# Turned tiles in pairs over four PSUM banks, magic numbers by matmuls of 512 columns, and a new order of loads and steps

### What is the reference?

```
x = x + tanh(g_xattn) * (gelu_tanh(layernorm(x) @ ctx.T) @ ctx)          # ctx: 256 x 512 per batch
x = x + tanh(g_ffn)  * lowprec(gelu(lowprec(layernorm(x), w_fc, b_fc)), w_proj, b_proj)
# lowprec(x, w, b): both operands rounded in blocks of 32 along K:
#   e = floor(log2(max|v|)); scale = 2**(e - 3); q = round(v / scale) * scale;  then q_x @ q_w.T + b
# x: 32 x 256 x 512, w_fc: 2048 x 512, w_proj: 512 x 2048, all float32
```

### Which lines change?

Turned tiles are counted in groups of one or two: the ring has four banks (two taken from the results of `mix`, which keep two), and one ScalarE copy moves both tiles of a pair. The magic numbers of a turned tile are added and subtracted by one matmul of 512 columns each, with the identity repeated four times, where there were four of 128 columns each. The first `magnitudes` of a group of tokens are taken four hidden tiles at once. VectorE combines the two halves of the partitions by a maximum on 64 partitions and one copy, where there were two copies and a maximum. Loads, and the steps of TensorE, ScalarE and VectorE, are in a new order; the diff shows them.

```diff
@@
 FC_RING = 4
+MIX_RING = 2
+TURN_RING = 4
 WARM = (20, 36, 8, 20)
@@
-TURNS = ([("xn", n) for n in range(0, 4)] + [("fc", 0), ("xn", 4), ("fc", 1)] + [("xn", n) for n in range(5, 8)]
-         + [("xq", 0), ("xq", 1), ("fc", 2), ("fc", 3), ("xq", 2), ("fc", 4), ("fc", 5), ("xq", 3)]
-         + [("fc", n) for n in range(6, 11)] + [("xq", 4)] + [("fc", n) for n in range(11, 16)]
-         + [("xq", n) for n in range(5, 8)])
-TURN = {step: n for n, step in enumerate(TURNS)}
+TURNS = [("xn", 0, 1), ("xn", 1, 1), ("xn", 2, 2), ("xn", 4, 2), ("fc", 0, 2), ("xq", 0, 2), ("xn", 6, 2),
+         ("fc", 2, 2), ("fc", 4, 2), ("fc", 6, 2), ("fc", 8, 2), ("xq", 2, 2), ("xq", 4, 2), ("fc", 10, 2),
+         ("fc", 12, 2), ("fc", 14, 2), ("xq", 6, 2)]
+TURN = {(kind, first + j): n for n, (kind, first, count) in enumerate(TURNS) for j in range(count)}
+TURN_BANK = [sum(count for _, _, count in TURNS[:n]) for n in range(len(TURNS))]
@@
         pexp = sb("pexp", [P, D], BF16)
-        pother = sb("pother", [P, D], BF16)
         pstep = sb("pstep", [P, D], BF16)
...
         hexp = sb("hexp", [P, TOK], BF16)
-        hother = sb("hother", [P, TOK], BF16)
         hstep = sb("hstep", [P, TOK], BF16)
...
         ps_h = psum("ps_h", [P, 2, TOK], F32)
-        ps_o = psum("ps_o", [P, GT, D], F32)
-        ps_t = psum("ps_t", [P, RING, KT, P], F32)
+        ps_o = psum("ps_o", [P, MIX_RING, D], F32)
+        ps_t = psum("ps_t", [P, TURN_RING, KT, P], F32)
@@
+            if m < MIX_RING:
+                return ps_o[:, m, :]
             if m < GT:
-                return ps_o[:, m, :]
+                return ps_t[:, m].rearrange("p k n -> p (k n)")
             n = m - GT
@@
             load_x(1)
+            load_x(3)
+            load_x(2)
             load_cols(0)
-            load_x(2)
-            load_x(3)
+            load_x(4)
             load_rows(0)
+            load_x(5)
+            load_cols(1)
             load_fc(0)
-            load_x(4)
-            load_x(5)
-            load_fc(1)
-            load_cols(1)
+            load_rows(1)
             load_x(6)
             load_x(7)
+            load_fc(1)
             load_cols(2)
-            load_rows(1)
+            load_fc(2)
+            load_rows(2)
+            load_fc(3)
             load_proj(0)
+            load_cols(3)
             load_proj(1)
-            load_fc(2)
-            load_cols(3)
-            load_fc(3)
-            load_rows(2)
+            load_biases()
+            load_rows(3)
+            load_proj(2)
             load_fc(4)
-            load_proj(2)
-            load_rows(3)
             load_proj(3)
-            load_biases()
             for m in range(GT):
@@
                 place = TURN[kind, n]
-                if place >= RING:
-                    pe.wait_ge(copied, place - RING + 1)
+                _, first, count = TURNS[place]
+                bank = (TURN_BANK[place] + n - first) % TURN_RING
+                users = [p for p in range(place) if (bank - TURN_BANK[p]) % TURN_RING < TURNS[p][2]]
+                if users:
+                    pe.wait_ge(copied, users[-1] + 1)
                 if kind == "xn":
...
                     for k in range(KT):
-                        mm = pe.transpose(ps_t[:, place % RING, k, :], xn[:, n % (RING * MB), k * P:(k + 1) * P], eye[:])
+                        mm = pe.transpose(ps_t[:, bank, k, :], xn[:, n % (RING * MB), k * P:(k + 1) * P], eye[:])
                 else:
@@
                     magic = magic.rearrange("p r q -> p (r q)")
+                    whole = ps_t[:, bank]
                     for k in range(KT):
-                        out = ps_t[:, place % RING, k, :]
-                        pe.matmul(out, src[:, k * P:(k + 1) * P], eye[:], is_transpose=True, start=True, stop=False)
-                        pe.matmul(out, magic, eye16[:], start=False, stop=False)
-                        mm = pe.matmul(out, magic, minus16[:], start=False, stop=True)
-                mm.then_inc(turned, 1)
+                        pe.matmul(whole[:, k, :], src[:, k * P:(k + 1) * P], eye[:], is_transpose=True, start=(k == 0), stop=False)
+                    pe.matmul(whole, magic, eye16[:].unsqueeze(1).broadcast_to([P, KT, P]), start=False, stop=False)
+                    mm = pe.matmul(whole, magic, minus16[:].unsqueeze(1).broadcast_to([P, KT, P]), start=False, stop=True)
+                if n == first + count - 1:
+                    mm.then_inc(turned, 1)
@@
                 pe.wait_ge(rows_in[b], 16)
-                if b >= RING:
-                    pe.wait_ge(x2_ready, m - RING * MB + 1)
+                if m >= MIX_RING:
+                    pe.wait_ge(x2_ready, m - MIX_RING + 1)
                 for c in range(FT):
-                    mm = pe.matmul(ps_o[:, m % (RING * MB), :], act1[:, b, c, m % MB * P:(m % MB + 1) * P],
+                    mm = pe.matmul(ps_o[:, m % MIX_RING, :], act1[:, b, c, m % MB * P:(m % MB + 1) * P],
                                    rows[:, b, c, :], start=(c == 0), stop=(c == FT - 1))
@@
-                if m < GT:
-                    pe.wait_ge(x2_ready, GT + m + 1)
+                if m < MIX_RING:
+                    pe.wait_ge(x2_ready, MT - MIX_RING + m + 1)
+                elif m < GT:
+                    pe.wait_ge(copied, len(TURNS))
                 else:
@@
             scores(0)
+            turn("xn", 2)
+            turn("xn", 3)
             mix(0)
-            turn("xn", 2)
             mix(1)
-            turn("xn", 3)
-            turn("fc", 0)
             scores(1)
             turn("xn", 4)
-            turn("fc", 1)
             turn("xn", 5)
...
             mix(3)
-            turn("xn", 6)
-            turn("xn", 7)
+            turn("fc", 0)
+            turn("fc", 1)
             scores(2)
...
             turn("xq", 1)
+            mix(4)
+            mix(5)
+            turn("xn", 6)
+            turn("xn", 7)
+            for n in range(2, 6):
+                turn("fc", n)
             scores(3)
-            turn("fc", 2)
-            turn("fc", 3)
-            mix(4)
+            for n in range(6, 10):
+                turn("fc", n)
             turn("xq", 2)
-            mix(5)
-            turn("fc", 4)
-            turn("fc", 5)
             turn("xq", 3)
             mix(6)
+            mix(7)
             fc(0, 0)
-            mix(7)
             fc(0, 1)
-            turn("fc", 6)
+            turn("xq", 4)
+            turn("xq", 5)
             fc(0, 2)
             fc(0, 3)
-            turn("fc", 7)
-            fc(0, 4)
-            fc(0, 5)
-            turn("fc", 8)
-            fc(0, 6)
-            turn("fc", 9)
-            fc(0, 7)
             turn("fc", 10)
-            turn("xq", 4)
-            fc(0, 8)
             turn("fc", 11)
+            for n in range(4, 9):
+                fc(0, n)
+            turn("fc", 12)
+            turn("fc", 13)
             fc(0, 9)
-            turn("fc", 12)
-            fc(0, 10)
-            turn("fc", 13)
-            fc(0, 11)
-            fc(0, 12)
             turn("fc", 14)
             turn("fc", 15)
-            fc(0, 13)
-            fc(0, 14)
-            fc(0, 15)
-            turn("xq", 5)
+            for n in range(10, 16):
+                fc(0, n)
             turn("xq", 6)
             turn("xq", 7)
-            for n in range(0, 15):
+            for n in range(0, 13):
                 fc(1, n)
             project(0, 0)
+            fc(1, 13)
+            fc(1, 14)
             fc(1, 15)
@@
             def copy(kind, n):
                 place = TURN[kind, n]
+                count, bank = TURNS[place][2], TURN_BANK[place] % TURN_RING
                 act.wait_ge(turned, place + 1)
...
                         act.wait_ge(s_ready, b - RING + 1)
-                    dst, src = xnT[:, b % RING, :, m * P:(m + 1) * P], ps_t[:, place % RING]
+                    dst = xnT[:, b % RING, :, m * P:(m + count) * P]
                 else:
-                    dst, src = (fcT if kind == "fc" else xqT)[:, :, n * P:(n + 1) * P], ps_t[:, place % RING]
-                nc.scalar.copy(dst, src).then_inc(copied, 1)
+                    dst = (fcT if kind == "fc" else xqT)[:, :, n * P:(n + count) * P]
+                nc.scalar.copy(dst.rearrange("p k (c n) -> p c k n", c=count), ps_t[:, bank:bank + count]).then_inc(copied, 1)
@@
                                      ACT.Abs).then_inc(habs_ready, 1)
+            def magnitudes_four(g, c):
+                n = NC * g + c
+                if n >= RING:
+                    act.wait_ge(habs_used, n - RING + 1)
+                if n == 0:
+                    act.wait_ge(o_ready, MT)
+                act.wait_ge(gelu_done, HT * g + HC * (c + 1))
+                nc.scalar.activation(habs[:, n % RING], upper(hid[g][:, HC * c:HC * (c + 1), :]), ACT.Abs).then_inc(habs_ready, 2)
@@
             gelu1(0)
+            copy("xn", 2)
+            norm1(2)
             magnitudes_fc(0)
-            copy("xn", 2)
```

(137 more changed lines are left out.)

### What did one profiled run look like?

One profiled execution on the slowest core, in us unless ns is written; L12 is line 12 of the kernel. 1 busy time (PEld: TensorE's weight loads), 2 busy tenths in 40 slices (PEclk: granted clock), 3 DMA queues, 4 the chain that ended last, 5 costly groups with the idle time before them and its releaser, 6 DMA issues.

```text
span 126.4 us, 2016 instructions; the slowest of 8 cores (123.7 to 126.4 us)
## 1 busy us (share of the span) xinstructions
PE 116.9 (93%) x750; PEld 75.2 (60%) x758; DVE 105.5 (83%) x178; ACT 83.7 (66%) x116; POOL 18.7 (15%) x44
## 2 busy tenths in 40 slices
PE   4999799999969999999999999699999999999950
PEld 4999449857858666466687658344444444444420
DVE  1615289969599959999999999999999999999980
ACT  4511427799898979998999999699995704300000
POOL 2312004800300005343400000000000001900000
PEclk9999999999999999999999999999999999999999
DMA  3799999999999999149699200000000000987045
GB/s 127 165 289 318 240 355 343 331 342 344 337 344 335 307 361 179 31 75 201 119 201 320 91 0 0 5 0 0 0 0 0 0 0 3 102 114 124 0 169 163
DMA packets 6686, 20.33 MB, mean 161 GB/s; under 512 B 788, under 2 KB 788, under 8 KB 5780
## 3 DMA queue, kind: packets, MB, share of 16 engines
q1 hardware_dynamic: 5040, 17.05, 42.0%
q0 software_dynamic: 1632, 3.15, 15.7%
q10 hardware_dynamic: 4, 0.00, 0.0%
HBM read 14.95 MB, written 3.15 MB: 143 GB/s over the span
## 4 chain that ended last, share of the span: by engine, by line
PE 58%; DMA 18%; ACT 11%; SPq 8%; issue 2%; DVE 1%; DVEq 1%; ACTq 0%
DMA fc_raw<-w_fc_dram 18%; PE ps_h L399 12%; PE ps_o L413 11%; PE ps_o L381 6%; PE ps_t L399 5%; PE ps_h L413 5%; PE ps_t L413 5%; PE ps_t L357 5%; SPq L206 4%; ACT habs L584 3%; PE ps_h L370 3%; ACT hid L568 3%; PE ps_t L359 2%; PE ps_t L358 2%; ACT fcT L541 2%
## 5 line engine op out<-in xcount | busy, mean ns | idle before, releaser
L399 PE MATMUL ps_h<-xqT,fcT 128*128 128x512 bf16 x90 | 22.5, 379 | 1.4 <-ACT xqT L541 1.0
L928 DVE TENSOR_TENSOR hq<-hid,hinv 128x1024 int16<-128x1024 f32 (+2 forms) x13 | 19.1, 1466 | 0.1
L584 ACT ACTIVATE habs<-hid 128x1024 bf16<-128x1024 bf16 x16 | 16.9, 1074 | 0.3
L568 ACT ACTIVATE hid<-ps_h,fc_bias 128x512 f32<-128x512 f32 x24 | 15.9, 698 | 1.3 <-PE ps_h L399 1.3
L381 PE MATMUL ps_o<-ctx,act 128*128 128x512 f32 x32 | 15.2, 601 | 0.7 <-ACT act L552 0.7
L370 PE MATMUL ps_h<-norm,ctx 128*128 128x256 f32 x64 | 14.7, 382 | 1.1 <-ACT xqT L541 1.1
L399 PEld LDWEIGHTS ps_h<-xqT,fcT 128*128 128x128 bf16 x96 | 8.8, 98 | 11.1 <-ACT xqT L541 1.7
L357 PE MATMUL ps_t<-eye,fc_raw 128*128 128x128 f32 x64 | 15.1, 278 | 0.0
L413 PE MATMUL ps_o<-projT,hq 128*128 128x512 bf16 x63 | 14.1, 379 | 0.1
L358 PE MATMUL ps_t<-eye,fcmagic 128*128 128x128 bf16 x64 | 14.0, 219 | 0.0
L359 PE MATMUL ps_t<-minus,fcmagic 128*128 128x128 bf16 x64 | 14.0, 219 | 0.0
(11 more groups left out here) (87 smaller groups left out, 217.1 us busy)
## 6 DMA issues: line engine op xcount, KB each, us to landing
fc_raw<-w_fc_dram SPq DMA_DIRECT2D x3, 1024.0 KB, 23.1
x<-x_dram SPq DMA_DIRECT2D x8, 256.0 KB, 9.6
ctx<-cols_dram SPq DMA_DIRECT2D x4, 512.0 KB, 13.9
ctx<-rows_dram SPq DMA_DIRECT2D x4, 512.0 KB, 19.2
proj_front<-w_proj_dram SPq DMA_DIRECT2D x2, 1024.0 KB, 19.5
proj_tail<-w_proj_dram SPq DMA_DIRECT2D x2, 1024.0 KB, 29.3
x<-y_bias POOLq DMA_DIRECT2D x2, 1024.0 KB, 8.6
out_dram<-x SPq DMA_DIRECT2D x8, 256.0 KB, 4.3
```

What stands on the lines that cost most here:

```text
L399: mm = pe.matmul(hidden_bank(g, t), fcT[:, k, t * P:(t + 1) * P], xqT[:, k, TOK * g:TOK * (g + 1)], start=(k == 0), stop=(k == KT - 1))
L568: nc.scalar.activation(hid[g][:, t, :], hidden_bank(g, t), ACT.Gelu, bias=fc_bias[:, t:t + 1]).then_inc(gelu_done, 1)
L584: nc.scalar.activation(habs[:, c % RING, 2 * k:2 * k + 2, :], upper(hid[g][:, t:t + 2, :]), ACT.Abs).then_inc(habs_ready, 1)
L928: nc.vector.tensor_tensor(hq[g][:, at, tok].bitcast(I16), hid[g][:, at, tok], hinv[:, tok].unsqueeze(1).broadcast_to([P, end - t, tok.stop ...
```

### How long did it take before?

| | |
|---|---|
| time, median of 2 runs | 127.97 us (127.82 to 128.12) |
| profiled execution, its own time / span | 128.16 us / 126.4 us |
| TensorE (PE) busy | 116.9 us, 93% |
| VectorE (DVE) busy | 105.5 us, 83% |
| ScalarE (ACT) busy | 83.7 us, 66% |
| DMA read from HBM | 14.95 MB |
| copies of turned tiles (fcT, 128x512) | 591 ns each |
| magnitudes (128x1024) | 1074 ns each |

### What was predicted before the run?

TensorE and VectorE together were taken to set the end. The walk brought fc(1) about 1.5 us forward, the magics added 0.2: gain 1.7 us, 127.97 - 1.7 = 126.3 us, range 124.2 to 128.2.

### Faster or slower?

Change in run time: +0.75%.

| | before | after |
|---|---|---|
| time, median of the comparison | 127.74 us | 128.46 us |
| ratio after/before, 95% interval | | 1.0075 [1.0053, 1.0096] |
| spans of the eight cores, profiled execution | 123.7 to 126.4 us | 125.2 to 127.9 us |
| ScalarE busy | 83.7 us | 82.6 us |
| VectorE busy | 105.5 us | 104.5 us |

The change made the kernel 0.75% slower; the ratio leaves out executions in which some cores ran at a lowered clock (up to 148 us), the medians keep them. ScalarE and VectorE had about 1 us less to do, TensorE about the same. Both profiled executions took longer than the median of their kernel (128.16 and 129.65 us), and the slowest core of the second one, core 4, is late from its start: its first gelu1 stands at 15.99 us of the span, that of the others at 13.95 to 14.58.

What follows compares the result with a forecast made beforehand.

Steps and rivals of the forecast that it cites:

- the walk through the new order: New order walked with the profiled durations: fc(1) about 1.5 us sooner, hidden rounding about 2.2; the smaller sets the end.
- What bounds the end: From first fc(1) matmul to last projection, TensorE and VectorE have no hole; TensorE can't end sooner unless VectorE does.
- TensorE's waits in front: In the first 50 us, earlier fc loads and turns ahead of mix close some 1.0 us of TensorE's waits.
- ScalarE's saving: Joined copies save about 0.12 us per pair, 1.8 for 15; joined magnitudes some 1.2; matters only where TensorE waits.
- VectorE and the magics: Fewer VectorE copies at hidden scales and projection halves save about 1 us; wide magics on TensorE at most about 0.5.
- The loads: Ahead of fc: earlier fc loads, with turns ahead of mix, close some 1.0 us of TensorE's waits.
- The strongest way to a slower kernel: With two result banks mix(4) waits for VectorE's late residuals; fc(0) starts some 2 us later than walked, giving 128.5 us.

### Why was the prediction wrong?

Predicted were 126.3 us (124.2 to 128.2) and a gain; the median is 128.46 us, and the ratio 1.0075 [1.0053, 1.0096] is a loss. The step that failed is the walk through the new order, told third below.

**What bounds the end: right.** The last stretch, from the first steps of fc(1) (the hidden values of the second half of the tokens) to the last projection, was read as TensorE without a hole, fed by VectorE just in time. It takes 39.9 us before and 40.0 after. The kernel could only be won ahead of it.

**TensorE's waits in front: right, and worth nothing.** The forecast was that the new order closes them. It did: from scores(0), the first product of the attention, to fc(0, 0), the first tile of hidden values, TensorE was busy 38.2 to 38.6 of 38.9 to 40.7 us before, and 42.5 of 42.5 after. But the closed run is longer, since four turns and one mix stand in it that came later before. fc(0, 0) starts 42.5 to 42.8 us behind scores(0), where it started 39.3 us behind it on the median core.

**The walk of the order: the step that failed.** The forecast took closed waits of TensorE in front for time won, gave ScalarE weight only where TensorE waits for it, and got fc(1) 1.5 us sooner and the rounding of the hidden values 2.2 us sooner. Counted from scores(0), fc(1) came 1.1 us later (69.8 us for 68.7 on the median core), and VectorE's first rounding of hidden values 0.6 us later. From the first gelu to the last copy of a turned tile the kernel is held by ScalarE, whose work there is 25.6 us before and 25.2 after. That part took 26.3 and 26.1 us (medians), while TensorE, with less left to do, got 3.6 us of holes where it had 1.2. Work that was moved out of this part was moved out of the shade of ScalarE, while ahead of it the same work made TensorE's closed run 3.2 us longer and the first gelu of hidden values 1.3 us later (39.97 us behind the first gelu1, the gelu of the attention, where it was 38.67). Up to the third gelu both engines are closely matched: ScalarE ends its instruction before the third gelu 0.11 us ahead of it, which waits for TensorE. Two runs fit that. 1.7 us of TensorE's work left out ahead of the first gelu brought 0.7 us on a core undisturbed by loads, and 1.6 us of ScalarE's work left out behind it brought none, its place taken by a wait of 1.71 us for TensorE. A run that lightened both brought 0.2 us on that part, as the next copy waited instead, so what lightening both would give is not shown.

**ScalarE's saving: mis-sized.** 3.0 us were expected (0.12 per pair of copies, 1.2 for joined magnitudes). A pair takes 0.90 us where two copies took 0.96, and four tiles of magnitudes 1.81 where two pairs took 1.91:

```profile
71.14 1.92 ACT L542 CAST fcT<-ps_t 128x1024 bf16<-128x1024 f32 x2
```

(two pairs, started 0.9 us apart, one behind the other.) That is 15 x 0.06 + 6 x 0.1 = 1.5 us, and ahead of fc(1) ScalarE had 1.0 us less to do. By the mean duration of one (591 ns for 512 columns, 1011 for 1024) a pair would save 0.17 us, but back to back the copies start only 0.48 us apart, since the end of one overlaps with its successor. The Trainium skill (ScalarE: Activation LUTs, What ACT_TABLE_LOAD costs) gives 186 ns + 0.833 ns per element for an ACTIVATE with immediate scale and bias, and an overlap of about 93 ns back to back. The durations here lie within some 35 ns of it (591 ns for 613 at 512 elements, 1011 for 1039 at 1024; magnitudes of 1024 take 1074); the saving by the distance of starts, 0.06 us, is below the 0.09 that these two figures make (an estimate). The kernel before showed this distance: 0.96 us for two copies of 512, and 0.96 for magnitudes of 1024, in proportion. With the copies made single again in the new order the way from the first gelu1 to the last copy took 0.25 us longer.

**VectorE and the magics: no gain.** About 1 us was expected on VectorE, and the scales of the hidden values took 0.33 us less each, which is the right size. At most 0.5 us was expected for 24 turns on TensorE; a turn with magics took 0.87 us for 0.90, some 0.8 us in all, so this term was set too low:

```profile
28.18 0.44 PE ps_t L362 x4
28.62 0.21 PE ps_t L363
28.84 0.22 PE ps_t L364
29.05 0.44 PE ps_t L362 x4
```

The kernel before, with these two operations put in and nothing else changed, had a ratio of 1.0012 [0.9979, 1.0046].

**The loads: not seen.** The forecast named the earlier fc loads as a gain and passed over the biases. The projection bias is read to all partitions, and stood now in the middle of the loads. Around it the DMA engines stayed busy and moved 120 GB/s over 3 us, where with that load put last they moved 331; the last fc and projection loads landed later, and on some cores ScalarE waited up to 1.8 us for them. With that load put last and all else as changed, the ratio to the kernel before fell from 1.0075 to 1.0038 [1.0005, 1.0072], and the way from the first gelu1 to the last copy of a turned tile took 65.7 us on all eight cores instead of 65.7 to 67.4. The two ratios were measured in different comparisons and their intervals overlap: the traces show the mechanism, and its size in the time is uncertain.

**The main cause of the loss,** then, is the new order of steps and loads. The wide matmuls for the magics and VectorE's maximum cost nothing (ratio 1.0012 alone), copies in pairs save 0.25 us, the joined magnitudes are shorter by their rows, and TensorE waited for nothing at the shared banks; the last two were not run by themselves. About half of the loss (0.0037 of 0.0075, of uncertain size) is the wide bias amid the loads, by the run that put it last. The rest is that ScalarE, which holds the way to fc(1), waits longer between its first gelu1 and its first gelu: 6.9 us for 5.0 on the median core, and still 6.9 with the bias last, against 1.0 us of work saved. The waits are for TensorE, at gelu1 and at the first pair of turned fc tiles. The one attempt to fill them failed: with magnitudes brought forward into them ScalarE waited 5.9 us for loads that landed at 22.7 to 32.2 us, and the kernel was 1.6% slower than before. That this second half comes from the order of steps is by exclusion and by the count of waits; no run put the old order of steps under the new loads.

The strongest way to a slower kernel was named as TensorE waiting for VectorE at the two result banks, which would give 128.5 us. That this lies next to the measured 128.46 is luck. TensorE waited for nothing there; it was VectorE that waited 7.8 us for mix:

```profile
DVE x L717 <- PE ps_o L387: 7.8, 5, 4.2
```

### What carries over to other kernels?

When two engines are nearly matched, walk both through a new order, with their own durations; closing the waits of one by moving work forward can take that work out of the time in which the other was the limit. Before counting on joined instructions, compare the cost of one size with that of twice the size in the rows: if they are in proportion there is little to save. Put broadcast loads behind the loads that a chain waits for, and look at the slowest core, since late loads hit some cores and not others.

### What was not expected of the hardware?

The load of one row of 512 values to 128 partitions (256 KB), with the small fc bias behind it, lowered the bandwidth from 331 to 120 GB/s over 3 us while the DMA engines stayed busy (share 1.06 against 0.95). With the wide one moved away and the small one left, the dip was gone, on all eight cores (103 to 147 GB/s with it, 314 to 349 without).

A memset of GpSimd of 1.70 us held an operation of VectorE of 0.18 us up to 1.30 us, although the two touch different data, and the first gelu came 0.7 us later on all cores. The operation took 0.18 us on all eight cores without the memset, and with it 1.30 to 1.32 us, ending within 0.05 us of the memset, in both kernels that had one. The Trainium skill (GPSIMD Engine Reference, 1. Specifications) says that GpSimd shares its SBUF interfaces with VectorE, with contention for some kinds of VectorE instruction; the row agrees with it in kind.
